# Cross-attention norm chain moved from VectorE to Pool, whole-tile exponentials, four pn buffers, expert bias in group 12

### What does this kernel compute?

```python
x = _layernorm(x + _L0_attn_ref(x, ...))             # 1024 keys, rope, rmsnorm on q and k
x = _layernorm(x + _L0_xattn_ref(x, ctx, ctx, ...))  # the change is mostly here
x = _layernorm(x + _L0_ffn_ref(x, ...))              # router, experts, combine

def _layernorm(x, eps=1e-05):
    m = jnp.mean(x, axis=-1, keepdims=True)
    v = jnp.var(x, axis=-1, keepdims=True)
    return (x - m) / jnp.sqrt(v + eps)

def _L0_xattn_ref(q, k, v, ...):                     # H = D = 16, 64 keys
    qh, kh, vh = ...                                 # three projections with bias
    attn = jax.nn.softmax(jnp.einsum('bhqd,bhkd->bhqk', qh, kh) * D ** -0.5, axis=-1)
    out = jnp.einsum('bhqk,bhkd->bhqd', attn, vh)
    return out @ Wo.T + bo
```

### What does the change do?

Four things change together. The norm chain of cross-attention leaves VectorE's program and stands in Pool's, after an iteration's four `normalise` operations (a Newton step has four operations instead of three there, as no scalar_tensor_tensor is used); ScalarE applies the first norm one iteration later in program order. The fourth tile's exponentials, 16 operations by head with the maximum as bias and an accumulated sum, become one operation like those of the other tiles, and VectorE subtracts and sums for that tile too. `pn` has four buffers instead of two, and the jobs are dealt anew to the two `W` banks. The load of `b2` is issued at the start of self-attention's iteration 11 instead of the end of iteration 12, and Pool splits `b2` before it adds the residual's bias instead of after.

```diff
             for i in range(GROUPS):
+                if i == PAIRS - AHEAD:
+                    sp.wait_ge(qn_ready, PAIRS)
+                    for dst, src in ((b2, io["b2"]), (b2_mask[:], io["b2_mask"]), (b2_ones[:], io["b2_ones"])):
+                        sp.dma_start(dst, src).then_inc(bias_loaded, 16)
                 if i == EARLY_GROUP:
...
                     load_shift(i + 1)
-                if i == PAIRS - AHEAD + 1:
-                    sp.wait_ge(qn_ready, PAIRS)
-                    for dst, src in ((b2, io["b2"]), (b2_mask[:], io["b2_mask"]), (b2_ones[:], io["b2_ones"])):
-                        sp.dma_start(dst, src).then_inc(bias_loaded, 16)
             store_attn(2 * GROUPS - 1)
...
 
-            pool.wait_ge(residual_rows, 16 * 2)
-            pool.wait_ge(proj_rows, 16 * 2)
-            for k in range(2):
-                nc.gpsimd.tensor_tensor(xb[k], xb[k], kept["b_proj"][:, None, :].to_broadcast([P, CHUNK, C]),
-                                        ALU.add).then_inc(residual_ready, 1)
             pool.wait_ge(rotated, PAIRS)
...
             step(nc.gpsimd.tensor_copy(b2p[:], b2))
+            pool.wait_ge(residual_rows, 16 * 2)
+            pool.wait_ge(proj_rows, 16 * 2)
+            for k in range(2):
+                nc.gpsimd.tensor_tensor(xb[k], xb[k], kept["b_proj"][:, None, :].to_broadcast([P, CHUNK, C]),
+                                        ALU.add).then_inc(residual_ready, 1)
 
...
         mx = sb("mx", [P, 2, H])
-        less_mx = sb("less_mx", [P, H])
         z = sb("z", [P, 2, H * KC])
...
         pT = sb("pT", [P, PAIRH, CW])
-        total, total_act = sb("total", [P, 2, H]), sb("total_act", [P, H])
+        total = sb("total", [P, 2, H])
         rden = sb("rden2", [P, CHUNK, H])
-        pn = sb("pn", [P, 2, H * KC])
+        pn = sb("pn", [P, CHUNK, H * KC])
         oT = sb("oT2", [P, 2, CW])
...
 
-        BANK_USE = ((("P2", -1), ("aT", 2), ("x1T", 1), ("O", -1), ("P0", 0)),
-                    (("P3", -1), ("V", -1), ("proj", 2), ("q", 1), ("P1", 0)))
+        PROB_BANK = (1, 0, 1, 0)
+        BANK_USE = ((("P1", -1), ("P3", -1), ("V", -1), ("proj", 2), ("O", -1)),
+                    (("P2", -1), ("aT", 2), ("x1T", 1), ("q", 1), ("P0", 0)))
         FIRST = {"aT": A0, "proj": A0, "x1T": B0, "q": B0}
...
                 wait(pe, taken["q"], b_count(c))
-                if t == 0:
-                    wait(pe, z_ready, p_count(c - 1, 2))
-                elif t == 1:
-                    wait(pe, exp_done, p_count(c - 1, BY_HEADS))
-                else:
-                    pe.wait_ge(z_ready, p_count(c, t - 2))
+                wait(pe, z_ready, p_count(c, t) - 2)
                 for g in range(2):
...
                     bank_free(pe, 0, 0, c)
+                    turn_probs(c - 1, 1)
+                    bank_free(pe, 1, 0, c)
                     turn_probs(c - 1, 2)
...
                 if before:
-                    bank_free(pe, 1, 0, c)
+                    bank_free(pe, 0, 1, c)
                     turn_probs(c - 1, 3)
...
                 if c + 2 < CHUNKS:
-                    bank_free(pe, 0, 1, c)
+                    bank_free(pe, 1, 1, c)
                     turn_rows(c + 2)
                 if before:
-                    bank_free(pe, 1, 1, c)
+                    bank_free(pe, 0, 2, c)
                     values(c - 1)
-                if c + 1 < CHUNKS:
-                    bank_free(pe, 0, 2, c)
-                    turn_normed(c + 1)
                 if now:
                     scores(c, 3)
+                if c + 1 < CHUNKS:
+                    bank_free(pe, 1, 2, c)
+                    turn_normed(c + 1)
                 if c + 2 < CHUNKS:
-                    bank_free(pe, 1, 2, c)
+                    bank_free(pe, 0, 3, c)
                     project(c + 2)
-                if before:
-                    bank_free(pe, 0, 3, c)
-                    output(c - 1)
                 if c + 1 < CHUNKS:
...
                     query(c + 1)
+                if before:
+                    bank_free(pe, 0, 4, c)
+                    output(c - 1)
                 if now:
-                    bank_free(pe, 0, 4, c)
+                    bank_free(pe, 1, 4, c)
                     turn_probs(c, 0)
-                    bank_free(pe, 1, 4, c)
-                    turn_probs(c, 1)
 
...
                 wait(act, normalised, p_count(c - 1, t))
-                if t == BY_HEADS:
-                    for j in range(H):
-                        head = slice(j * KC, (j + 1) * KC)
-                        ins = nc.scalar.activation(pr[:, t, head], SS[t % 2][:, head], ACT.Exp,
-                                                   bias=less_mx[:, j:j + 1], scale=float(D) ** -0.5,
-                                                   accum_out=total_act[:, j:j + 1])
-                else:
-                    ins = nc.scalar.activation(pr[:, t, :], z[:, t % 2, :], ACT.Exp, scale=float(D) ** -0.5)
-                ins.then_inc(exp_done, 1)
+                nc.scalar.activation(pr[:, t, :], z[:, t % 2, :], ACT.Exp, scale=float(D) ** -0.5) \
+                    .then_inc(exp_done, 1)
 
...
                 now, before = c < CHUNKS, 1 <= c <= CHUNKS
-                if before:
-                    probs_out(c - 1, 2)
-                    probs_out(c - 1, 3)
                 if now:
                     expo(c, 0)
+                if before:
+                    probs_out(c - 1, 3)
+                if A0 <= c + 1 < CHUNKS:
+                    first_norm(c + 1)
                 if c + 2 < CHUNKS:
                     rows_out(c + 2)
+                if before:
+                    values_out(c - 1)
                 if now:
                     expo(c, 1)
-                if before:
-                    values_out(c - 1)
-                if c >= 2:
-                    second_norm(c - 2)
                 if c + 1 < CHUNKS:
...
                     expo(c, 2)
+                if c >= 2:
+                    second_norm(c - 2)
+                if now:
                     expo(c, 3)
...
                     probs_out(c, 1)
-                if c + 2 < CHUNKS:
-                    first_norm(c + 2)
+                    probs_out(c, 2)
 
...
                 dve.wait_ge(max_ready, p_count(c, t))
-                if t == BY_HEADS:
-                    wait(dve, exp_done, p_count(c - 1, BY_HEADS))
-                    ins = nc.vector.tensor_scalar(less_mx[:], mx[:, t % 2, :], -float(D) ** -0.5, None, ALU.mult)
-                else:
-                    wait(dve, exp_done, p_count(c, 0) if t == 2 else p_count(c - 1, 2 - t))
-                    ins = nc.vector.tensor_tensor(z[:, t % 2, :].rearrange("p (h k) -> p h k", k=KC),
-                                                  SS[t % 2][:].rearrange("p (h k) -> p h k", k=KC),
-                                                  mx[:, t % 2, :, None].to_broadcast([P, H, KC]), ALU.subtract)
-                ins.then_inc(z_ready, 1)
+                wait(dve, exp_done, p_count(c, t) - 2)
+                nc.vector.tensor_tensor(z[:, t % 2, :].rearrange("p (h k) -> p h k", k=KC),
+                                        SS[t % 2][:].rearrange("p (h k) -> p h k", k=KC),
+                                        mx[:, t % 2, :, None].to_broadcast([P, H, KC]), ALU.subtract) \
+                    .then_inc(z_ready, 1)
 
...
                 dve.wait_ge(exp_done, p_count(c, t))
-                sums_of = total_act[:]
-                if t != BY_HEADS:
-                    sums_of = total[:, t % 2, :]
-                    nc.vector.tensor_reduce(sums_of, pr[:, t, :].rearrange("p (h k) -> p h k", k=KC), AX.X, ALU.add) \
-                        .then_inc(total_ready, 1)
-                    dve.wait_ge(total_ready, c * (CHUNK - 1) + t + 1)
+                nc.vector.tensor_reduce(total[:, t % 2, :], pr[:, t, :].rearrange("p (h k) -> p h k", k=KC), AX.X,
+                                        ALU.add).then_inc(total_ready, 1)
+                dve.wait_ge(total_ready, p_count(c, t))
                 wait(dve, normalised, p_count(c - 1, t))
-                nc.vector.reciprocal(rden[:, t, :], sums_of).then_inc(rden_ready, 1)
+                nc.vector.reciprocal(rden[:, t, :], total[:, t % 2, :]).then_inc(rden_ready, 1)
 
...
                 dve.wait_ge(done, count)
-                return norm_statistics(nc, CHUNK, lambda t: y[:, t, :], stats[:, which])
-
-            def norm(ins, first, last):
-                def both(t):
-                    return t[:, first:last + 1].rearrange("p w t -> p (w t)")
-
-                link(ins)
-                norm_factors(nc, link, stats[:, first:last + 1].rearrange("p w t s -> p (w t) s"),
-                             mv[:, first:last + 1].rearrange("p w t s -> p (w t) s"), both(var),
-                             (both(ln_r), both(ln_t), both(ln_h)), both(ln_m)).then_inc(factors, 1)
+                if count > 1:
```

(105 more changed lines are left out.)

### What does the profiler show before the change?

The page is one execution under the profiler, slowest core; times in us unless marked ns, Lnnn a source line. Parts: engine busy times, 40 slices in busy tenths (PEclk is TensorE's granted clock), DMA queues, the critical chain, the costliest instruction groups (busy, mean ns, idle before and its releaser), DMA issues. The chain is left out here.

```text
span 1067.3 us, 19332 instructions
## 1 busy us (share of the span) xinstructions
PE 893.7 (84%) x7708; PEld 414.0 (39%) x7708; DVE 594.1 (56%) x1151; ACT 740.9 (69%) x1109; POOL 232.6 (22%) x122
## 2 busy tenths in 40 slices
PE   5759999999999999989599968888888476579884
PEld 2422323233232332223133345555555344466652
DVE  7943335453344434412832378888988656526676
ACT  2347999899998989989399946666667544424434
POOL 4422211222112221002800044444433200010000
PEclk9788999999999999999799999898899879769996
DMA  3267123221122211254000031111300030000003
GB/s 116 72 104 169 45 53 80 70 58 43 41 70 70 62 43 37 71 158 136 1 11 11 10 104 40 40 40 50 135 1 1 0 159 3 2 4 2 2 2 158
DMA packets 92312, 60.70 MB, mean 57 GB/s; under 512 B 41009, under 2 KB 87985, under 8 KB 91825
## 3 DMA queue, kind: packets, MB, share of 16 engines
q1 hardware_dynamic: 92208, 59.28, 19.8%
HBM read 42.48 MB, written 16.78 MB: 56 GB/s over the span
## 5 line engine op out<-in xcount | busy, mean ns | idle before, releaser
L601 ACT ACTIVATE prob<-S 128x1024 f32<-128x1024 f32 x512 | 480.5, 1027 | 65.8 <-PE S L394 65.7
L408 PE MATMUL O<-prob,vall 128*32 128x512 f32 x2048 | 250.0, 607 | 0.0
L394 PE MATMUL S<-qst,kst 64*128 64x512 f16 x1024 | 169.7, 388 | 18.4 <-ACT prob L601 11.1
L394 PEld LDWEIGHTS S<-qst,kst 64*128 64x128 f16 x1024 | 35.4, 94 | 194.8 <-ACT prob L601 171.5
L408 PEld LDWEIGHTS O<-prob,vall 128*32 128x32 f32 x2048 | 54.0, 110 | 119.0 <-issue 111.4
L921 POOL TENSOR_TENSOR early<-early 128x1024 f32<-128x1024 f32 x11 | 21.9, 1989 | 281.3 <-DVE early L714 281.3
L1420 POOL TENSOR_TENSOR pn<-pr,rden 128x1024 f32<-128x1024 f32 x32 | 60.5, 1902 | 98.4 <-DVE rden L1345 53.6
L327 PE MATMUL X<-wqkv,early 128*128 128x256 f32 (+1 forms) x176 | 67.3, 516 | 9.5 <-DVE parts L683 9.5
L1136 PE MATMUL SS<-early 64*128 64x256 f32 x256 | 41.5, 449 | 28.5 <-DVE z L1331 25.3
L714 DVE COPY early<-X 128x512 f32<-128x512 f32 x22 | 15.2, 692 | 78.8 <-PE X L327 78.8
L728 DVE COPY oT<-O 128x512 f32<-128x512 f32 x32 | 22.0, 689 | 56.4 <-PE O L408 56.4
(11 more groups left out here) (187 smaller groups left out, 1449.9 us busy)
## 6 DMA issues: line engine op xcount, KB each, us to landing
qk_parts<-parts SPq DMA_DIRECT2D x64, 128.0 KB, 2.0
qst<-qk_parts SPq DMA_DIRECT2D x96, 64.0 KB, 2.4
kst<-qk_parts SPq DMA_DIRECT2D x96, 64.0 KB, 2.4
attn_scratch<-attn SPq DMA_DIRECT2D x32, 128.0 KB, 2.1
w<-in_W SPq DMA_DIRECT2D x1, 4096.0 KB, 12.5
w<-in_W2T SPq DMA_DIRECT2D x1, 4096.0 KB, 13.0
out<-x_all SPq DMA_DIRECT2D x8, 512.0 KB, 2.9
at<-attn_scratch SPq DMA_DIRECT2D x24, 128.0 KB, 2.8
```

Of the source, the lines that this page charges most:

```text
L394: mm = pe.matmul(S[tile % 3][:, parity * QW:(parity + 1) * QW], kst[rows, b % 2, pair, kt * P:(kt + 1) * P], qst[rows, b % 2, pair, qh * Q ...
L408: mm = pe.matmul(O[h * VW:(h + 1) * VW, :], vall[:, (b * KT + kt) % VSLOTS, g * HG + h, :], prob[:, n % PROBS, h, :], start=(kt == 0), sto ...
L601: nc.scalar.activation(prob[:, n % PROBS, 2 * j:2 * j + 2, :].rearrange("p h q -> p (h q)"), S[tile % 3][:], ACT.Exp, scale=1.0 / (D ** 0. ...
```

### How long did it take before?

| | before |
|---|---|
| time, median of 3 runs | 1058.84 us (1058.46 to 1061.18) |
| the profiled execution | 1069.04 us |
| its span in the trace | 1067.3 us |
| TensorE busy | 893.7 us (84%) |
| VectorE busy | 594.1 us (56%) |
| ScalarE busy | 740.9 us (69%) |
| Pool busy | 232.6 us (22%), 122 instructions |

### What happened to the run time?

The kernel now needs 4.7% less time.

The changed kernel took 1008.90 us (median of 4 runs, 1007.62 to 1010.66) where the kernel before, on the same chip, took 1060.01 us (median of 4). The ratio is 0.9525, 95% interval 0.9504 to 0.9546: 51 us less.

A forecast was written before the change was run, and what follows sets the result against it. The prediction took VectorE and its norm chain to bound cross-attention, with TensorE next: iterations from 29.8 to 26.3 us, 3.5 us gained in about seven of eight, 24 us, plus 0 to 2 from `b2`; 1034 us, between 1018 and 1050.

The forecast's parts named there:

- The earlier bias only moves Pool work inside self-attention: Self-attention: loading and splitting `b2` earlier only shifts Pool work and 1 MB of loading, as TensorE sets the stage; 0 to 2 us.
- VectorE and the order around its norm chain set cross-attention's pace: Cross-attention: 29.8 us per iteration, with a chain of 8.6 us, mostly because three small operations last until a Pool operation ends.
- Pool's 23 small operations take 5 to 6 us and stay hidden: Cross-attention: the chain on Pool adds 5 to 6 us, bringing Pool to about 17 us; needed an iteration later, it should be hidden.
- the rival by which they take 0.6 us each: Cross-attention: chain on Pool 13 us, holding up first norm, query and scores; iterations about 31 us, kernel about 1067; slower 0.08.
- TensorE has 24.6 us of work: Cross-attention: TensorE's 22.3 of 27 us, scaled to 29.8, is 24.6; with some new waits 26.3 per iteration, gaining 3.5.
- the predicted floor of about 24 us: Cross-attention: TensorE is next to bound the iteration, which, from its 24.6 us of work, can't fall below about 24 us.
- About seven of the eight iterations gain: 24 us: Cross-attention: the gain of 3.5 us per iteration, counted for about seven of eight iterations, gives 24 us.

### Why was the prediction wrong?

The prediction said faster, 1034 us between 1018 and 1050; the time was 1008.9. The direction was right, and so was its account of what set cross-attention's pace. One step failed, one term was mis-sized, and the four `pn` buffers had no term. Of the 26 us that the sum missed, some 14 lay in self-attention and 12 in cross-attention; either alone would have left the time inside the range.

The main cause of the 51 us is that Pool's large operations no longer hold up the small norm operations of VectorE that TensorE waits for. It acted in two places and was worth some 36 us, with the new order and banks that helped to bring it about; the other 16 came when the norm chain left VectorE altogether.

In self-attention, Pool's split of the bias lay over VectorE's early norm chain (for the chunks prepared ahead), which took 16.2 us instead of 3.3 and held TensorE for 12.9 us. With only the bias moved the kernel took 1045.2 us, 15.2 less than before. In cross-attention the chain at the end of VectorE's iteration took 8.6 us in most iterations, and the rest of the gain, 36 us, came there. Starting from the bias moved alone (1045.2 us), the new order with whole-tile exponentials but with two `pn` buffers took 1050.5 us, with a chain of 7.0 us. With four buffers, so that Pool's operations end before the chain, it took 1024.8, with a chain of 3.3 us. With the chain on Pool, so that it no longer stands before VectorE's next maximum, it took 1008.9.

- *The earlier bias only moves Pool work inside self-attention, which TensorE sets: 0 to 2 us.* This step failed. TensorE does set that stage, but it stood 12.9 us for a job behind the early norm chain. The prediction had seen small VectorE operations last as long as Pool's in cross-attention, and did not look for the same collision where the diff moved Pool's longest operations. Measured: 15.2 us.
- *VectorE and the order around its norm chain set cross-attention's pace.* Right: the chain's 8.6 us fell to 3.3 us where Pool was idle when it came, and on Pool it no longer delays the next maximum.
- *Pool's 23 small operations take 5 to 6 us and stay hidden.* Nearly: they took 6.4 us, at 0.20 to 0.24 us each; the rival by which they take 0.6 us each and make the kernel slower did not come. Not all of it was hidden: in each iteration ScalarE waited 2.2 us for the result, and TensorE stood 1.35 us behind ScalarE.
- *TensorE has 24.6 us of work, so with some new waits 26.3 us per iteration, a gain of 3.5 us.* The term was mis-sized: the iteration, measured from VectorE's first maximum to the next one's, became 23.8 us, a gain of 6.0. The 24.6 us were busy time at a mean granted clock of 0.91, part of it the slow operations after each stand. In the changed kernel, with a stand of 1.35 us instead of 4.25, the clock was 1.00 and the work 22.4 us. That the iteration still ended near the predicted floor of about 24 us is partly luck: the floor held too much work and no stand.
- *About seven of the eight iterations gain: 24 us.* The number of iterations was nearly right and the size not: 35.6 us in the trace. The first iteration gave 7.4 us (24.9 to 17.5 us), the next five between 4.4 and 6.7 us each, and the seventh 0.2 us.
- The four `pn` buffers had no term in the sum. Putting the changed kernel back to two cost 24.7 us (1033.6 us), more than any other part that was put back or moved alone; with the chain on VectorE as well, two instead of four cost 25.7 us. With the chain on Pool there was no small VectorE operation to hold up. There Pool stood 8.8 us until a transpose freed a buffer, its chain started late, and TensorE stood 3.18 us instead of 1.35.

The parts are not independent, and the figures above hold for the order in which they were tried. Whether four buffers alone would have helped the old order was not tried, nor how the new order divides from the new banks. With the exponentials by head put back alone, the kernel took 1017.3 us, 8.4 more, of which only 3.9 us lie in cross-attention by the trace; the rest is not explained.

### What carries over to other kernels?

When a small VectorE operation lasts many times its usual length beside a Pool operation, look for every place where the two meet, and price a change by where it moves Pool's large operations, not only by the engine that it relieves. More buffers can be worth more than moving the work: here two more gained 24.7 us, as they let the off-path engine finish before the critical chain starts. And read TensorE's floor from an operation's time at the full granted clock, not from busy shares that contain its slow starts.

### What did the runs show of the hardware?

- The wait hits single-input operations too: a 128x4 tensor_scalar took 3.92 us beside a Pool operation of 4.07 us, 0.17 us alone. VectorE's large sum over one SBUF input took 1.22 us beside Pool's residual addition in the changed kernel, no longer than without Pool (1.21 us).
- Beside Pool's tensor_scalar on bf16 (5.45 us), VectorE's two-input operation ended 3.73 us after Pool's began, and the next three took 0.15 to 0.17 us while Pool still ran; the tensor_scalar behind them ended only with Pool's. Beside the second such Pool operation, a two-input one ended 3.73 us after Pool's start again. Why is not shown, and spans on Pool are rough in the profile.
- A linked 128x8 operation on Pool came every 0.29 us (0.20 us of it busy), on VectorE every 0.20 us (0.17 us busy), so the chain cost 6.4 us on Pool with 23 operations and 3.3 us on VectorE with 19.
- TensorE's granted clock was 1.00 over the 100 us from 640 to 740 us in the changed kernel, where it stood once in an iteration, for 1.35 us. It averaged 0.94 in the iteration with two `pn` buffers, where it stood 3.18 us. With the chain on VectorE and a stand of 2.7 us it averaged 1.00 in one iteration and 0.94 in the ones before and after it.
